# Stacks of q and k read by halves of the heads, one k product two units sooner, turned maxima copied for two heads at a time

**Trace summary.** One profiled execution on the slowest core, in us unless ns is written; L12 is line 12 of the kernel. 1 busy time (PEld: TensorE's weight loads), 2 busy tenths in 40 slices (PEclk: granted clock), 3 DMA queues, 4 the chain that ended last, 5 costly groups with the idle time before them and its releaser, 6 DMA issues. The chain is left out here.

```text
span 1300.4 us, 32359 instructions
## 1 busy us (share of the span) xinstructions
PE 1085.9 (84%) x9894; PEld 772.9 (59%) x9895; DVE 972.2 (75%) x2213; ACT 567.5 (44%) x1025; POOL 488.6 (38%) x603
## 2 busy tenths in 40 slices
PE   3778998999898888989888671899999999999970
PEld 2445666666665566656565441777777777777650
DVE  1668888888887889888887653677777787777754
ACT  1435555555554666676666420222323232223225
POOL 1334344334433534555653573122232223222224
PEclk7889999999999999999999755999999999999995
DMA  8476866785647688779986576742222222222228
GB/s 199 125 176 167 204 131 182 175 212 122 175 112 166 156 239 241 189 216 271 256 209 205 173 267 234 282 122 41 41 44 41 44 45 41 44 41 42 45 30 262
DMA packets 153670, 194.03 MB, mean 149 GB/s; under 512 B 30636, under 2 KB 133948, under 8 KB 149323
## 3 DMA queue, kind: packets, MB, share of 16 engines
q1 hardware_dynamic: 138568, 174.14, 49.9%
q0 software_dynamic: 13296, 17.83, 8.1%
q10 hardware_dynamic: 1728, 1.06, 0.4%
HBM read 122.63 MB, written 66.16 MB: 145 GB/s over the span
## 5 line engine op out<-in xcount | busy, mean ns | idle before, releaser
L1436 PE MATMUL HB<-xhi,W 128*128 128x128 f16 x2272 | 292.7, 221 | 21.2 <-issue 16.6
L1436 PEld LDWEIGHTS HB<-xhi,W 128*128 x2272 | 202.1, 98 | 66.2 <-issue 47.7
L1642 POOL DMA_INDIRECT d_sums<-ysc,tok x71 | 110.8, 1560 | 332.9 <-ACT ysc L1502 214.1
L1436 PE MATMUL HB<-xlo,W 128*128 128x128 f16 x1136 | 225.2, 220 | 0.0
L866 DVE TENSOR_REDUCE peaks<-SA 128x4 f32<-128x1024 f32 x128 | 156.6, 1224 | 65.5 <-PE SA L718 65.1
L1156 ACT ACTIVATE PT<-SB 128x1024 f32<-128x1024 f32 x128 | 131.1, 1024 | 119.3 <-PE SB L766 116.9
L1436 PEld LDWEIGHTS HB<-xlo,W 128*128 x1136 | 112.0, 99 | 49.7
L1558 DVE SCALAR_TENSOR_TENSOR hlo<-HB,hhi 128x512 f16<-128x512 f32 x142 | 98.2, 691 | 55.4 <-ACT hhi L1494 51.6
L1494 ACT ACTIVATE hhi<-HB 128x512 f16<-128x512 f32 x142 | 84.2, 593 | 119.6 <-DVE HB L1550 119.5
L1502 ACT ACTIVATE ysc<-yb,wv 128x256 f32<-128x256 f32 x71 | 36.1, 508 | 191.9 <-DVE yb L1582 189.1
L1550 DVE SCALAR_TENSOR_TENSOR HB<-HB,SC,b1c 128x512 f32<-128x512 f32 x142 | 107.1, 754 | 13.6 <-PE HB L1436 7.7
(11 more groups left out here) (205 smaller groups left out, 2373.7 us busy)
## 6 DMA issues: line engine op xcount, KB each, us to landing
wst<-in_w SPq DMA_DIRECT2D x32, 1024.0 KB, 9.8
d_w<-w SPq DMA_DIRECT2D x16, 1024.0 KB, 8.4
W<-d_w SPq DMA_DIRECT2D x16, 1024.0 KB, 7.1
k_stack<-d_k SPq DMA_DIRECT2D x96, 128.0 KB
XB<-d_rows SPq DMA_DIRECT2D x65, 130.0 KB
d_q<-q_part SPq DMA_DIRECT2D x16, 384.0 KB, 5.8
d_k<-k_part SPq DMA_DIRECT2D x16, 384.0 KB, 2.7
q_stack<-d_q SPq DMA_DIRECT2D x16, 384.0 KB, 4.6
```

The costliest lines, as they stand in the source:

```text
L1436: mm = pe.matmul(out, w.rearrange("p e n -> p (e n)"), x[n % 2][:, k, :], start=(k == 0 and half == 0 and x is xhi), stop=(k == KT - 1 and ...
L1642: pool.indirect_dma_start(YS, bass.IndirectOffsetOnAxis(ap=tok[n % 6][:, 0:1], axis=0), ysc[n % 2][:, :], None, compute_op=ALU.add).then_i ...
```

**Starting point.**

- time, median of 3: 1307.39 us (1307.11 to 1311.61)
- profiled execution, its own time: 1302.24 us
- its span in the trace: 1300.4 us
- TensorE matmul busy: 1085.9 us (84%)
- VectorE busy: 972.2 us (75%)
- ScalarE busy: 567.5 us (44%)
- GpSimd busy: 488.6 us (38%)
- TensorE busy in 100 to 345 us: 221.05 us of 245
- VectorE busy in 100 to 345 us: 209.54 us of 245

**Reference program.**

```python
x = layernorm(x + self_attention(x))             # scores = q k^T / 4 + bias(head, key)
x = layernorm(x + cross_attention(x, ctx, mask)) # 120 keys
probs = softmax(x @ gate_w.T)                    # 8 experts
topk_probs, topk_idx = top_k(probs, 2)
hidden = relu(einsum('th,ehf->tef', x, w1) + b1) # f = 1024
all_out = einsum('tef,efh->teh', hidden, w2) + b2
y = sum(gathered(all_out, topk_idx) * topk_probs)
x = layernorm(x + y)
```

**Patch.** The reads of both stacks are cut in two by heads: heads 0 to 7 may be read when the keyed scores of their two groups are done, heads 8 to 15 when those of the other two are. There are twice as many transfers, each of half the bytes, with a semaphore for each half, and TensorE waits for a half at groups 0 and 2. In step 0 the product of the next k stands in the gap of unit 1 and not of unit 3. The copy of the turned maxima into the stack becomes two copies, for two heads each, and each signals the keyed scores of its heads.

```diff
+    EARLY = {(1, 0): ("K", 1)}
+
+    def planned(u, half, i):
+        if isinstance(i, int) and i == 0 and (u, half) in ((1, 0), (3, 0)):
+            return EARLY.get((u, half), ("", 0))
+        return GAPS.get((u, half), ("", 0))
...
+        def read_half(n, b, k):
+            wait(sp, f"wr_{n}", (b + 1) * 16)
+            src = dpart[n].rearrange("k a (d m) t -> k (a d) (m t)", m=HM)[k]
+            for block0, part0, count in Q_RUNS if n == "q" else k_runs:
+                sp.dma_start(stack[n][block0 * HD:(block0 + count) * HD, k * HM:(k + 1) * HM, :]
+                             .rearrange("p m t -> p (m t)"),
+                             src[part0 * HD:(part0 + count) * HD, :]).then_inc(sem(f"st_{k}"), 16)
...
-                wait_apart(sp, "ST", 2 * NG * (i + 1), "wr_mask", 16)
-                read_stack("q", i + 1, Q_RUNS)
-                read_stack("k", i + 1, k_runs)
+                for k in range(KT):
+                    wait_apart(sp, "ST", 2 * NG * i + NG * (k + 1), "wr_mask", 16)
+                    for n in ("q", "k"):
+                        read_half(n, i + 1, k)
...
-                    wait(pe, "st_q", 16 * N_Q * (b + 1))
-                    wait(pe, "st_k", 16 * N_K * (b + 1))
+                if g % 2 == 0 and half == 0:
+                    wait(pe, f"st_{g // 2}", 16 * (N_Q + N_K) * (b + 1))
...
-                    wait(pe, "aux", NG * b + g + 1)
+                    wait(pe, "aux", 2 * (NG * b + g) + 1)
                 else:
+                    wait(pe, "aux", 2 * (NG * b + g) + 2)
                     wait(pe, "E", 2 * (NG * b + g) + 1)
...
-                wait(pe, "auxc", NG * b + g + 1)
                 for j in range(GH):
+                    if j % 2 == 0:
+                        wait(pe, "auxc", 2 * (NG * b + g) + j // 2 + 1)
...
-                dve.tensor_copy(stack[q][PROD:PROD + AUX, GH * g:GH * g + GH, :],
-                                mts[0:AUX, :].unsqueeze(1).to_broadcast([AUX, GH, L])
-                                ).then_inc(sem(f"aux{c}"), 1)
+                for h in (GH * g, GH * g + 2):
+                    dve.tensor_copy(stack[q][PROD:PROD + AUX, h:h + 2, :],
+                                    mts[0:AUX, :].unsqueeze(1).to_broadcast([AUX, 2, L])
+                                    ).then_inc(sem(f"aux{c}"), 1)
```

More of the change, by code:

```diff
@@ L809, in gap @@
         def gap(u, half, i):
-            if (u, half) in GAPS:
-                name, off = GAPS[u, half]
+            name, off = planned(u, half, i)
+            if name:
                 item(name, i + off, i)
@@ L1134, in first_part @@
         def first_part(u, half, i):
-            name, off = GAPS.get((u, half), ("", 0))
+            name, off = planned(u, half, i)
             b = i + off
```

**Predicted.** In the attention steps TensorE was taken to run almost without a break, leaving its waits to win. From 1307.4 us, 5 us for the second step's head and 4 us for the copies gave 1298 us, between 1289 and 1310.

**After the run.** Change in run time: -0.94%.

| | before | after |
|---|---|---|
| time, median of 6 | 1307.25 us | 1294.16 us (1290.24 to 1298.11) |
| ratio of the times | | 0.9906 (0.9881 to 0.9931) |
| profiled execution, its own time | 1302.24 us | 1293.62 us |
| span | 1300.4 us | 1291.6 us |
| VectorE busy, instructions | 972.2 us, 2213 | 979.3 us, 2341 |

A forecast was written before the change was run, and what follows sets the result against it.

The forecast's parts named there:

- TensorE's waits are what is left to win: Attention steps: TensorE runs almost without a break; the change's waits are 21.3 and 14.6 us for the copy, 18.3 for k stacks.
- The head of the second step, 5 us: Second step's head: the 3.71 us stack wait goes, plus 1.66 us as the product behind it ran at half clock.
- The start, nothing: Start, 14.6 us of stack wait: first half may land sooner, but the next q product needs x queued behind all reads.
- The halves bring nothing in steady steps: Steady steps: stacks are never waited for, so reading them by halves gains nothing there.
- The copies, 4 of 14 us: Waits for the copy of turned maxima: 66 waits can each shrink by 0.2 us, 14 us in all; 4 us kept.
- VectorE's price: VectorE: 128 more instructions, estimated at 0.05 to 0.1 us each.
- Part of the gain turns into other waits: Copy gain: part of it turns into waits for maxima or exponentials.
- The strongest way to the other side, x late by 4 us in most steps: Doubled reads hold the queue some 4 us longer; TensorE waits about 1 us for x in most of 16 steps: 1314 us.

**Why the prediction was right, and where its sum was wrong.**

The time forecast was 1298 us, the measured one 1294.16 us. **The main cause of the gain is the signal at half of the copy**: with the split copies alone the kernel took 0.9945 of the time before (0.9922 to 0.9969), 7.2 us (4.0 to 10.2), and a steady step 42.24 us and not 42.84. With the same two copies but a wait for both, the step was 42.85 us and the time 0.36% over that of before, so it is the earlier signal that pays, not the shorter instruction. The stacks read by halves and the k product two units sooner, with the old copy, brought 0.32% (0.09 to 0.56), 4.2 us. The two add to 11.4 us; the whole brought 0.94%, 12.3 us, which is the same within the intervals.

**TensorE's waits are what is left to win: right.** TensorE's busy time hardly moved (1085.9 to 1084.5 us); its waits for the copy fell from 35.9 to 19.0 us, and the one for the second step's stacks vanished. That fall of 16.9 us is more than the whole gain of 12.3 us, as other waits took the place of some.

**The head of the second step, 5 us: the wait was read rightly, the clock's share did not come.** The forecast took away the stack wait of 3.71 us, and 1.66 us more for a product of q that ran at half clock behind it. The wait went. But the faster product only met the next wait: after the change it took 1.89 us and not 3.65, and TensorE then waited 1.46 us for VectorE's maxima, where it had waited for nothing before:

```profile
74.63 0.60 PE L718 MATMUL SA<-k_stack,q_stack 99*128 99x256 bf16 x4
```

These scores, right behind the product, came at 66.55 us after the change. They were 8.08 us sooner, the scores ahead of the product 7.95 us: 0.13 us is left of the 1.66. So the 4.2 us that the halves and the early k brought lie near the forecast's 5 us in part by luck; 0.58 us of them, in the trace, were won at the start (the product of q there at 28.67 us, 29.25 before). With the early k alone 3.20 us of the wait stayed, since whole stacks wait for the last keyed scores; with the halves alone the wait went, but 1.25 us for x stood in its place. The times don't show that the two need each other: alone the early k brought 0.10% and the halves 0.15%, neither clear of nothing, and together 0.32%. How much the profile shows depends on the granted clock: the product of q stands 7.94 us sooner after the change, and 3.29 us sooner with the halves and the early k but the old copy. These are the windows of 30 to 73 us of the kernel before, of the change, and of the halves and early k with the old copy (us; busy time and instructions of TensorE, its weight loads, VectorE, ScalarE, GpSimd; granted clock; DMA share; GB/s):

```profile
30.00:73.00 43.00, 30.21 (x192) 18.80 (x192) 23.89 (x47) 13.78 (x22) 11.15 (x14) 0.82 0.62 161
```

```profile
30.00:73.00 43.00, 30.89 (x223) 20.15 (x221) 29.02 (x59) 17.75 (x30) 14.59 (x17) 0.97 0.72 208
```

```profile
30.00:73.00 43.00, 32.17 (x201) 20.35 (x200) 24.26 (x47) 16.25 (x27) 11.13 (x14) 0.83 0.61 178
```

The clock is 0.82, 0.97 and 0.83 there, between the levels of 1.2 and 2.4 GHz; the same 8 products of q took 3.65, 1.89 and 2.27 us. The Trainium skill, "TensorE: Matmul & The Clock Gate", section "Part 1: The HAM clock gate (the "warmup" mystery)", says that the slow level is the default, that activity releases it, and that the count of slow matmuls varies between runs of one kernel. The traces agree as far as they go: these windows differ, and six executions of the changed kernel had mean granted clocks of 0.935 to 0.945. Whether the 0.97 comes of the copies filling step 0 better, or of chance in one execution, stays open.

**The start, nothing: right in its reason.** The first scores began 5.04 us sooner, but x, queued behind all reads, held the next product for 3.68 us; 1.16 us of the gain was left, which the forecast had at nothing.

**The halves bring nothing in steady steps: right.** With the reads by halves alone a steady step took 42.83 us, 42.84 before.

**The copies, 4 of 14 us: this is the term that was mis-sized; it measured 7.2 us.** Two errors partly cancelled. The saving of one wait was put at half of a copy of 0.42 us, some 0.2 us; the smaller copy takes 0.28 us, not 0.21, so the signal comes 0.14 us sooner, and 66 waits at 0.14 us make 9.2 us, not 14. The 0.42 us is the copy for cross attention; that for self attention had a median of 0.53 us, but of the two copies the first was shorter than the whole by much the same, 0.13 to 0.20 us in the median of each group. The Trainium skill, "VectorE: DVE Perf Modes", section "The TRN2 errata — SBUF-src ops pay a fixed extra latency per instruction", says that an operation that reads SBUF exceeds its specified time by a fixed cost for each instruction, so that the ratio falls as the operand grows. The trace agrees: 0.28 and 0.42 us for 512 and 1024 elements, on a straight line, leave 0.14 us that doesn't depend on size. Much more of the 9.2 us survived than the share of 4 in 14 that was kept, as the waits for the copy follow each other in a step with little slack between. From one product of q to the next a step lasts 43.03 us before (from 285.72 us on) and 42.36 us after (from 277.13 us on); within it, the lead of the keyed scores over the step before the change is 0.14 us in unit 2, 0.26 us in unit 4, 0.40 us in unit 5 and 0.53 us in unit 6: 0.12 to 0.14 us more at each of the four copies that TensorE waited for. In unit 4 another wait took most of the place of that for the copy, the stack of cross q being due just ahead; the first row is of before, the others of after:

```profile
311.33 0.60 PE L766 MATMUL SB<-q_stack,k_stack 111*128 111x256 bf16 x4 [1.41 <-DVE q_stack L891]
...
302.03 0.58 PE L753 MATMUL SA<-ck_stack,cq_stack 99*128 99x120 bf16 x8 [1.26 <-DMA cq_stack<-d_cq]
302.48 0.60 PE L785 MATMUL SB<-q_stack,k_stack 111*128 111x256 bf16 x4
```

VectorE's price was guessed rightly, 7.1 us for 128 more instructions, 0.055 us each. With the two copies and a wait for both, where no earlier signal repays it, the kernel took 0.36% longer; that this loss is VectorE's price is not shown, as the steady step was as long as before.

**Part of the gain turns into other waits: right, but other ones.** Between 100 and 345 us the waits for the copy fell from 12.2 to 4.2 us, while the wait for the stack of cross q rose from 0.6 to 3.7 us and that for the exponentials from 3.5 to 4.0 us. The first was not in the forecast. There was hardly any slack for it: in the four steady steps up to 320 us the last transfer of that stack landed 0.1 to 0.2 us ahead of its scores before the change. After it, TensorE comes there 0.14 us sooner, and the read is issued as before (17.3 us behind the product of q, 17.2 before), but its last transfer lands 23.55 to 24.65 us behind the product and not 23.38 to 23.82. Why the transfer itself takes longer stays open. Over the whole of attention the wait for it is 6.4 us before and 11.5 us with the whole change, but 9.1 us with the early k alone, whose steady steps are as before, and 4.6 us with the two copies and a wait for both, so that total says little.

Some of the lead over the execution before was lost again to the clock. In the second step it stood at 9.74 us; an idle time of 2.09 us ahead of the first cross scores (1.48 us before), put down to issue, took 0.7 us of it, and a stretch at half clock from there on 3.0 us. In the last step of self attention it fell from 13.50 to 10.92 us, 1.17 and 1.09 us of it in two stretches at half clock; the wait of 1.89 us for the stack of cross q between them (0.40 us before) cost 0.58 us.

**The strongest way to the other side, x late by 4 us in most steps: it did not come.** The queue was held 4.3 us longer, as feared (8.33 us of issues for both stacks in a steady step, 4.01 before). But the reads of the first half start sooner in a steady step, 25.66 us behind the product of q and not 28.80, so x is asked for only 1.40 us later (35.13 against 33.73 us), and in the steady steps TensorE waits for x nowhere.

**What to carry to other kernels.**

Where one engine waits for a copy of which it first needs a part, a signal at that part can pay in every round, and the saving here was the time of the whole minus that of the part, fixed cost included, for each place that waits; the trace gives both times. Look also at what is due just behind that wait, as it takes over: here the stack of cross q, and behind a product that ran faster the maxima of VectorE. To take a wait away at the head of a loop, list all that it waits for: here the early product alone left 3.20 of 3.71 us, the reads by halves alone met a wait for x, and only with both was there no wait. Where transfers are cut in two, look at what is queued behind them.

**What was not expected of the hardware.**

Issuing a read took as long for half the bytes: six reads of 128 KB kept the queue for 2.75 us, six of 64 KB for 2.62 to 2.73 us, so cutting them in two doubles the time in which the queue can't issue anything else. And the same copy took three times as long in one place of nearly every step: of the 128 whole copies before, 13 took 1.17 to 1.26 us, each for the first group of self attention and each beside the same GpSimd instruction (q_part from q_rest and minus, 1.04 us), while the 65 with no GpSimd instruction beside them took 0.42 us, all of them. After the change the 133 free ones took 0.28 to 0.29 us, and the longest of the others 1.35 us. What of GpSimd holds the copy no experiment here shows.
